# Turning the exp words of two attention units with one DMA instead of two, with the products with V one unit later and two expert weight blocks loaded later

### What is the reference?

```python
q, k, v = _fq_sym(q, -1), _fq_sym(k, -1), _fq_sym(v, 2)
attn = jnp.einsum('bhqd,bhkd->bhqk', q, k)
attn = jax.nn.softmax(attn.astype(jnp.float32), axis=-1)
attn = _fq_unsigned(attn, axis=-1)          # 8 bits, scaled by the row's largest
out = jnp.einsum('bhqk,bhkd->bhqd', attn, v)
...
x = x + jnp.tanh(g_xattn[0]) * (out @ Wp + bp)
...                                         # layernorm, router, top 4 of 32 experts
x = x + jnp.tanh(g_ffn[0]) * (experts(h) + shared(h))
```

### Which lines change?

One DMA transpose turns the words of two units (24 chunks) and is issued after the exp of the second. The words have two buffers of two units each; the second lies where two experts' weights were loaded, so that 18 and not 20 weight blocks are loaded during the attention. The six buffers of turned words become three of two units. The unpacking runs seven units behind the maxima and not six, the products with V nine and not eight.

```diff
-        FIRST = 20
-        ROOM, KT_WORDS, V_WORDS = FIRST * FE, PAIRS * T // 2, NT * D // 2
+        FIRST, FIRST_ROOM = 18, 20
+        ROOM, KT_WORDS, V_WORDS = FIRST_ROOM * FE, PAIRS * T // 2, NT * D // 2
...
-        words = sb("words", [P, NW, CHUNKS * P], U16)
+        words = sb("words", [P, 3, CHUNKS * P], U16)
+        word_pairs = [words[:, 0:2, :], arena[:, FIRST * FE:FIRST_ROOM * FE].bitcast(U16).rearrange("p (b t) -> p b t", b=2)]
...
-        turned = pT[:].bitcast(U16)
+        turned = pT[:].bitcast(U16).rearrange("p (q b) c t -> p q (b c) t", b=2)
...
-        LAG_X, LAG_U, LAG_V = 3, 6, 8
+        LAG_X, LAG_U, LAG_V = 3, 7, 9
...
         def query_at(i):
-            t = (i + 23) // H
-            return t if (i + 23) % H == 0 and 1 < t < NT else None
+            t = (i + 22) // H
+            return t if (i + 22) % H == 0 and 1 < t < NT else None
...
         def tensor_heads(u):
-            pe.wait_ge(p_turned[u % NB], 16 * (u // NB + 1))
+            pe.wait_ge(p_turned[u // 2 % (NB // 2)], 16 * (u // NB + 1))
...
         def scalar_exp(u, half):
-            if u >= NW:
-                act.wait_ge(p_turned[(u - NW) % NB], 16 * ((u - NW) // NB + 1))
-            out = wide_bytes[:, u % NW, :, 0:1] if half == 0 else packed_bytes[:, u % NW, :].unsqueeze(2)
+            pair = u // 2
+            if pair >= 2:
+                act.wait_ge(p_turned[(pair - 2) % (NB // 2)], 16 * ((2 * pair - 4) // NB + 1))
+            out = wide_bytes[pair % 2][:, u % 2, :, 0:1] if half == 0 else packed_bytes[pair % 2][:, u % 2, :].unsqueeze(2)
...
         def gpsimd_unpack(u):
-            pool.wait_ge(p_turned[u % NB], 16 * (u // NB + 1))
+            pool.wait_ge(p_turned[u // 2 % (NB // 2)], 16 * (u // NB + 1))
...
         def sync_attention():
-                if 0 <= a < U:
+                if 0 <= a < U and a % 2 == 1:
+                    pair = a // 2
                     sp.wait_ge(exp_out, 2 * a + 2)
                     if a >= NB:
                         sp.wait_ge(heads_mm, a - NB + 1)
-                    nc.sync.dma_start_transpose(turned[:, a % NB, :, :], words[:, a % NW, :]).then_inc(p_turned[a % NB], 16)
+                    nc.sync.dma_start_transpose(turned[:, pair % (NB // 2)],
+                                                word_pairs[pair % 2].rearrange("p b t -> p (b t)")).then_inc(p_turned[pair % (NB // 2)], 16)
```

More of the change, by code:

```diff
@@ L162, in room_for @@
             taken[0] += words
-            assert taken[0] <= ROOM
+            assert taken[0] <= FIRST * FE
             return arena[:, taken[0] - words:taken[0]]
@@ L202, in build @@
         qT = sb("qT", [P, QR, H, P], BF16)
-        NB, NW, NU, MR = 6, 3, 3, 8
+        NB, NU, MR = 6, 3, 8
         WIDE, PACKED = NT // 2, NT // 4
         CHUNKS = WIDE + PACKED
-        words = sb("words", [P, NW, CHUNKS * P], U16)
+        words = sb("words", [P, 3, CHUNKS * P], U16)
+        word_pairs = [words[:, 0:2, :], arena[:, FIRST * FE:FIRST_ROOM * FE].bitcast(U16).rearrange("p (b t) -> p b t", b=2)]
         pT = sb("pT", [P, NB, CHUNKS, P], F16)
@@ L217, in build @@
         norm = sb("norm", [P, 2, H])
-        wide_bytes = words[:, :, 0:WIDE * P].bitcast(U8).rearrange("p b (t two) -> p b t two", two=2)
-        packed_bytes = words[:, :, WIDE * P:CHUNKS * P].bitcast(U8)
+        wide_bytes = [pair[:, :, 0:WIDE * P].bitcast(U8).rearrange("p b (t two) -> p b t two", two=2) for pair in word_pairs]
+        packed_bytes = [pair[:, :, WIDE * P:CHUNKS * P].bitcast(U8) for pair in word_pairs]
         turned_bytes = pT[:, :, WIDE:CHUNKS, :].bitcast(U8).rearrange("p b c (q two) -> p b c two q", two=2)
-        turned = pT[:].bitcast(U16)
+        turned = pT[:].bitcast(U16).rearrange("p (q b) c t -> p q (b c) t", b=2)
         stat = sb("stat", [P, 6])
@@ L356, in build @@
         exp_mm, exp_out, heads_mm = sem("exp_mm"), sem("exp_out"), sem("heads_mm")
-        p_turned = [sem(f"p_turned{n}") for n in range(NB)]
+        p_turned = [sem(f"p_turned{n}") for n in range(NB // 2)]
         p_unpacked = sem("p_unpacked")
@@ L660, in tensor_experts @@
             pe.wait_ge(exp_out, 2 * U)
-            for n in range(NB):
-                pe.wait_ge(p_turned[n], 16 * len(range(n, U, NB)))
+            for n in range(NB // 2):
+                pe.wait_ge(p_turned[n], 16 * len(range(2 * n, U, NB)))
             pe.wait_ge(heads_out_ok, NT)
@@ L1146, in vector_experts @@
             dve.wait_ge(exp_out, 2 * U)
-            for n in range(NB):
-                dve.wait_ge(p_turned[n], 16 * len(range(n, U, NB)))
+            for n in range(NB // 2):
+                dve.wait_ge(p_turned[n], 16 * len(range(2 * n, U, NB)))
             dve.wait_ge(heads_mm, U)
@@ L1296, in scalar_attention @@
             beside.start(scalar_values())
-            act.wait_ge(words_filled, 1)
+            act.wait_ge(words_filled, 2)
             for i in range(U + LAG_V):
@@ L1313, in scalar_experts @@
         def scalar_experts(slot):
-            for n in range(NB):
-                act.wait_ge(p_turned[n], 16 * len(range(n, U, NB)))
+            for n in range(NB // 2):
+                act.wait_ge(p_turned[n], 16 * len(range(2 * n, U, NB)))
             act.wait_ge(heads_mm, U)
@@ L1394, in gpsimd_late_constants @@
                                     base=0, pattern=[[1, P]], channel_multiplier=-1).then_inc(iota_made, 1)
-            nc.gpsimd.memset(words[:, :, 0:WIDE * P], 0x6400).then_inc(words_filled, 1)
+            for pair in word_pairs:
+                nc.gpsimd.memset(pair[:, :, 0:WIDE * P], 0x6400).then_inc(words_filled, 1)
             nc.gpsimd.memset(choose[:], SENT).then_inc(fillers, 1)
```

### What does the profiler show before the change?

One profiled execution on the slowest core, in us unless ns is written; L12 is line 12 of the kernel. 1 busy time (PEld: TensorE's weight loads), 2 busy tenths in 40 slices (PEclk: granted clock), 3 DMA queues, 4 the chain that ended last, 5 costly groups with the idle time before them and its releaser, 6 DMA issues.

```text
span 1089.9 us, 26433 instructions
## 1 busy us (share of the span) xinstructions
PE 912.3 (84%) x8928; PEld 547.3 (50%) x9056; DVE 940.4 (86%) x2077; ACT 799.3 (73%) x1506; POOL 626.5 (57%) x974
## 2 busy tenths in 40 slices
PE   4826999999999879998899789898897588989991
PEld 2402454544545444444454345454454486978880
DVE  6858999999999989999999899998895489776658
ACT  1336899888998868888898778988797133477870
POOL 4652455455554776778555775778858147045472
PEclk9958999999999999999999999999999599999996
DMA  5623999999989979999999979999889533458784
GB/s 194 116 58 73 165 183 176 185 194 202 202 158 176 169 133 168 174 197 189 182 168 178 170 114 160 173 185 175 137 142 185 198 102 107 156 160 239 206 254 146
DMA packets 501040, 181.24 MB, mean 166 GB/s; under 512 B 458279, under 2 KB 491303, under 8 KB 500906
## 3 DMA queue, kind: packets, MB, share of 16 engines
q1 hardware_dynamic: 493128, 160.36, 76.8%
q0 software_dynamic: 6144, 16.79, 5.3%
q10 hardware_dynamic: 1634, 2.39, 0.6%
HBM read 39.10 MB, written 27.13 MB: 61 GB/s over the span
## 4 chain that ended last, share of the span: by engine, by line
DVE 38%; PE 27%; POOL 10%; issue 9%; DMA 8%; ACT 6%; SPq 1%; POOLq 0%; ACTq 0%; DVEq 0%
DVE hmax L876 26%; PE banks L533 11%; PE banks L703 6%; DMA pT<-words 5%; ACT words L1271 4%; PE banks L711 3%; POOL pU L1449 2%; DVE x_sb L1180 2%; PE banks L675 1%; DMA y_rows<-pU 1%; PE banks L564 1%; PE banks L493 1%; POOL x_rows L1542 1%; PE banks L557 1%; DVE xn L922 1%
## 5 line engine op out<-in xcount | busy, mean ns | idle before, releaser
L1271 ACT ACTIVATE words<-banks,nbias,sq 128x1024 uint8<-128x1024 f32 x512 | 612.9, 1205 | 91.6 <-PE banks L533 64.7
L876 DVE TENSOR_REDUCE hmax<-banks 128x1 f32<-128x512 f32 x1024 | 642.4, 680 | 27.7 <-PE banks L533 15.6
L533 PE MATMUL banks<-arena,qT 128*128 128x512 bf16 x1920 | 519.3, 387 | 86.5 <-DVE hmax L876 57.8
L533 PEld LDWEIGHTS banks<-arena,qT 128*128 128x128 bf16 x2048 | 168.9, 98 | 324.0 <-DVE hmax L876 193.1
L1449 POOL CAST pU<-pT 128x1024 bf16<-128x1024 uint8 x256 | 264.1, 1041 | 48.3 <-DMA pT<-words 31.0
L1442 POOL TENSOR_TENSOR nb_t<-umax,sq 128x2 f32<-128x2 f32 x128 | 25.2, 197 | 211.0 <-DVE umax L881 207.4
L557 PEld LDWEIGHTS banks<-arena,pT 128*128 128x128 f16 x2048 | 105.5, 96 | 54.3 <-issue 10.5
L557 PE MATMUL banks<-arena,pT 128*128 128x16 bf16 x2048 | 115.3, 170 | 12.0 <-DMA pT<-words 3.4
L559 PE MATMUL banks<-v_corr,minus_offset 128*128 128x16 f16 x1024 | 101.1, 169 | 0.0
L1271 ACT ACTIVATION_READ_ACCUMULATOR words<-banks,nbias,sq 128x1 f32 x512 | 100.9, 197 | 0.0
L559 PEld LDWEIGHTS banks<-v_corr,minus_offset 128*128 128x128 f16 x1024 | 83.4, 97 | 25.8 <-issue 1.4
(11 more groups left out here) (301 smaller groups left out, 1008.1 us busy)
## 6 DMA issues: line engine op xcount, KB each, us to landing
arena<-in_experts SPq DMA_DIRECT2D x33, 384.0 KB, 4.7
pT<-x_rows SPq DMA_DIRECT2D x95, 128.0 KB, 2.3
y_rows<-pU SPq DMA_DIRECT2D x95, 128.0 KB
pT<-words SPq DMA_TRANSPOSE x256, 4.1
x_rows<-zero_rows SPq DMA_DIRECT2D x16, 256.0 KB, 3.7
xn<-in_ctxT ACTq DMA_DIRECT2D x4, 512.0 KB, 7.2
out_y<-x_sb SPq DMA_DIRECT2D x16, 128.0 KB, 1.8
x_sb<-in_x SPq DMA_DIRECT2D x1, 1920.0 KB, 14.8
```

Source lines behind the costliest of these rows:

```text
L533: return nc.tensor.matmul(out, qT[:, t % QR, h, :], kT[:, h // 2, k0:k0 + 512], start=True, stop=True)
L876: nc.vector.tensor_reduce(hmax[:, u % MR, m:m + 1], bank(j % 3), AX.X, ALU.max).then_inc(max_out, 1)
L1271: nc.scalar.activation(out, banks[:, b0:b0 + 2, :].rearrange("p m (n o) -> p (m n) o", o=1), ACT.Exp, bias=nbias[:, u % MR:u % MR + 1], sc ...
```

### How long did it take before?

| | before |
|---|---|
| time, median of 3 | 1097.96 us (1096.65 to 1100.44) |
| profiled execution, its own time | 1091.16 us |
| its span in the profile | 1089.9 us |
| VectorE busy | 940.4 us, 86% |
| TensorE busy (matmul) | 912.3 us, 84% |
| ScalarE busy | 799.3 us, 73% |
| GpSimd busy | 626.5 us, 57% |
| queue of the transposes, q1 | 160.36 MB, 76.8% of 16 engines' span |
| mean granted TensorE clock | 0.954 of full speed |

### What happened to the run time?

Change in run time: +3.8%.

The changed kernel takes 1139.17 us (1138.21 to 1141.62, 4 runs), against 1098.14 us (1096.65 to 1100.44, 4 runs) before: ratio 1.0375, 95% interval 1.035 to 1.040. It is 41 us slower.

What follows compares the result with a forecast made beforehand. VectorE was taken to set the attention's pace, with ScalarE's wait for word buffers the path the change alters. The sum was 1098 + 20 + 4 = about 1122 us, range 1088 to 1158.

Steps and rivals of the forecast that it cites:

- halving the number of transposes buys nothing: Attention: VectorE does not wait for SyncE and its queue, so fewer transposes alone gain no time.
- two buffers of two units leave too little time: ScalarE's word buffers: 5.60 us of exp plus a 24-chunk transpose must fit 11.72 us, leaving the transpose 6.1 us.
- the loss is 6.6 us of transpose against 6.1: Attention loop: 6.1 us per pair against 5.86, +0.24 x 128 = about 30 us, less some 10 of old waits.
- a slowed transpose has no slack left: Attention: a transpose slowed by a query, weights or zeroed rows has no slack; no size given.
- The deduction of 10 us: Attention loop: some 10 us of ScalarE's old 19.9 us of waits for transposes, taken off the 30 us loss.
- transposes also wait for the later products: Attention: each transpose also waits for products now issued in the same iteration; no size given.
- The end: After the last exp: the last pair lands some 2.5 us later, its two unpackings follow, +2 to 3 us.
- Loading two weight blocks later: Expert weights: the two blocks load under the shared tiles, costing 0 to 2 us.
- The way to the faster side: Attention: the pair lands in 5.5 us and most waits for words and unpacking go, about 1085 us; faster 0.24.

### Why the prediction had the direction right and the size too small

**Main cause.** ScalarE runs out of word buffers. The pair buffer comes back only after both of its units are written and a 24-chunk transpose has landed; with two such buffers ScalarE waited 67.1 us (49 times) for transposes, against 19.9 us (23 times) before. TensorE takes the units in a fixed order and stalls behind it, and VectorE, which sets the pace, gets its scores late. The loop from the first exp to the last grew from 750.3 to 785.8 us. With everything of the change kept but each unit turned by its own transpose at once, the kernel took 1096.5 us, the time of the kernel before (1096.4 us in the runs made beside it); with the pairs kept and a third pair of buffers added, the waits were gone, the loop was back at 750.5 us, and the kernel took 1108.5 us; with two pair buffers kept and each pair turned by two small transposes once it was full, ScalarE still waited 65.7 us and the kernel took 1128.1 us.

**That halving the number of transposes buys nothing: right.** With half as many transposes and a third pair of buffers the DMA share from 120 to 200 us was 0.84, against 1.02 with single transposes, both with no exp waiting for one, and no time came of it. The Trainium skill (SBUF — State Buffer, section The DMA setup-cost knee) says that every DMA pays a roughly fixed 2 us and advises coalescing where the transfer rate is the limit. The trace agrees that a larger transfer is cheaper per byte: 5.7 us for 24 chunks, 4.1 us for 12. Here the rate was not the limit; the time to give a buffer back was.

**That two buffers of two units leave too little time: right, and the cause of the loss.** It was forecast that the transpose has 6.1 us, on average. Both parts of that were off, and cancelled. ScalarE's exp and its accumulator read overlap, so a pair takes 4.86 us where all four exps follow one another, not the 5.60 us of added durations. And the average period of 2.93 us per unit includes slow stretches; the 16 units of a tile took as little as 44.1 us before the change, 2.76 us each. Four such periods less 4.86 us leave 6.2 us.

**That the loss is 6.6 us of transpose against 6.1, about 30 us less 10 for old waits: the mis-sized step.** The 6.6 us lay between two estimates. One, 7.1 us, took the slope from transposes of other tensors; the other, 5.5 to 6 us, does not follow from the shortest landing of 3.6 us, which with the same 0.24 us a chunk gives 6.5 us. The median transpose landed in 5.7 us, so by this sum of medians there would be no loss at all, and that the sum pointed to the slower side is owed in part to a term that was too long: luck. The loss comes from the spread, which the prediction named (a slowed transpose has no slack left) but put no price on: where ScalarE waited, from the end of the exp that filled the pair to the next write into it took 5.6 to 9.3 us, with a median of 6.8. Before, by the same reckoning, a transpose had about 3 x 2.76 - 2.48 = 5.8 us against a median of 4.1, which took in most late ones. Eight transposes were issued behind a query's and one behind a load of weights, up to 4.26 us late; what else makes a single transpose slow was not settled. The deduction of 10 us was too large: with the old waits of 19.9 us gone, in the kernel with single transposes, the loop was only 1.6 us shorter (748.7 us) and the kernel no faster (1096.5 against 1096.4 us). The loop lost 35.5 us against before, 37.1 us against the kernel with single transposes, where 20 us net were forecast. This is why the middle of 1122 us was 17 us too low, while 1139 us lay in the range of 1088 to 1158.

**That transposes also wait for the later products: wrong, at no cost to the sum.** 119 of 128 were issued within 0.05 us of the exp, and the other nine right behind another transfer in SyncE's queue.

**The end.** The last unpacking was forecast 2 to 3 us later after the last exp, and came 2 us later (11.0 against 9.1 us). Loading two weight blocks later was given 0 to 2 us, and cost nothing measurable: the kernel with single transposes keeps it and takes the time of before. The stretch after the last unpacking is 8.3 us longer in the profile of the changed kernel, but 7 us longer with single transposes too, so it is no effect of the pairing. Some 3 to 5 us of it lie behind the last expert matmul, where one gather of result rows kept GpSimd 17.1 us (17.9 us with single transposes) and none over 1.3 us in the profile before. Whether that belongs to the rest of the change or to the profiled executions isn't settled; that of before was a quick one, 1091.16 us against its median of 1098.14.

The first exp came 2.6 us later in the profile of the changed kernel. With single transposes and the same two fills it came at 86.47 us, as before, so the fills are not the reason. The set-up lost the time: its matmuls ran at about half speed until some 29 us, with single transposes until some 17 us, though the granted clock reads 1.00 from 15 to 30 us in both. The same four, in the changed kernel and then in the one with single transposes:

```profile
18.30 2.08 PE L495 MATMUL banks<-wq,hT_t 128*128 128x256 f32 x4
```

```profile
17.75 1.13 PE L495 MATMUL banks<-wq,hT_t 128*128 128x256 f32 x4
```

The kernel with a third pair of buffers shows the same slow set-up, until some 25 us. Why the executions differ there is left open.

**The way to the faster side** (the pair lands in 5.5 us and most waits go) failed on the spread: the median was near it, but ScalarE waited in some 40% of the rounds, and GpSimd's waits for transposes ahead of the unpacking rose from 31.0 to 87.2 us.

### What carries over to other kernels?

Joining two transfers cost buffer time twice here: the first half waited for the second, and the whole landed later. Before joining, work out the time from a buffer's last write to its next one, with the engine's densest pace, and compare it with the slow transfers, not the median one; two large buffers were worth less here than four small ones of the same total size (1139.2 against 1096.5 us). A busy DMA queue (a share of 1.02 here) was no reason to save DMA time, since nothing on the path waited for it.

### What did the runs show of the hardware that was not expected?

- A 24-chunk transpose holds SyncE's queue 3.1 to 3.7 us (median by buffer) against 1.44 us for 12 chunks, more than twice as long, though it lands only 1.6 us later.
- An exp of 128x1024 shows 1.20 us and its accumulator read 0.20 us, but the next exp starts 1.19 to 1.20 us after the first; adding the two durations overstates ScalarE's work.
- 19.9 us of waits of ScalarE for transposes before the change were worth next to nothing: in the kernel with single transposes, which has none, VectorE's idle time before the maxima was 24.7 us and not 27.7, and the time stayed the same.
- Half as many transposes, of twice the size, brought the DMA share of 120 to 200 us from 1.02 to 0.84 at the same pace of TensorE (851 matmuls in both).
